# Attention and a gated feed-forward on one core: six banks in pairs become seven single ones, and the turns move

## The chip, the cores and the metric

One core of a Trainium2 chip (trn2). The metric is the device time of one launch in microseconds (us); the time before is 1794.36 us, the median of 3 runs (1794.23 to 1795.19).

## The reference, cut to what matters

16 batches of x (256 channels, 512 positions) go through masked attention of 16 heads of width 16; its result goes through a feed-forward with weights rounded to three levels, and x is added at the end.

```python
Q, K, V = (proj(Wq), proj(Wk), proj(Wv))
att = jnp.einsum('bhqd,bhkd->bhqk', Q, K) * (1.0 / math.sqrt(Dh)) + b[0]
att = att * m + (1.0 - m) * NEG_INF
att = jax.nn.softmax(att, axis=-1)
y = jnp.einsum('bhqk,bhkd->bhqd', att, V)        # then transposed and reshaped
gate, up = jnp.split(jnp.einsum('bsd,hd->bsh', y, ternary_quant(w_gate_up)), 2, axis=-1)
h = rms_norm(jax.nn.silu(gate) * up)
return x + jnp.einsum('bsh,dh->bsd', h, ternary_quant(w_proj))
```

`ternary_quant` takes the mean magnitude of 64 neighbouring weights as a scale and rounds each weight to −1, 0 or 1 times it.

## The kernel before, in words

The kernel has two parts, `attention` (to about 1,053 us) and `feed_forward` (the rest, which the change leaves alone).

**Attention.** For each batch the heads are taken in 4 groups (`NG`) of 4 heads. Scores are computed twice. First with positions of q on the partitions, only to take the maximum of each row (the *max products*, L772, reduced by VectorE at L580); then, two groups later, with positions of k on the partitions (the *scores*, L732), where the maximum comes in as two more rows of the contraction, so that ScalarE can take the exponential straight from the bank (L487). Probabilities times values follow (L783), two units' worth at a time.

**Units.** The order is written out by hand. A batch has 32 *units*, 8 to a group. In unit u all engines do: one pair of max products (two heads, in two halves of TensorE's rows, into two banks), one pair of scores of the group two steps back, and in every other unit four heads' values. Between units stand *turns*, at most one in a unit: a `max` turn transposes a group's maxima (L670), `qk` projects a half of q or k of the next batch (L655), `v` its values (L664), `y` transposes a finished tile of the result (L674). All turns use one bank, `misc`, one after the other, each waiting until the one before is copied out (`after`).

**The ring.** Three places (`RING`) of two banks each are handed round: max pair, score pair, max pair, score pair. `last_user` finds who had a place last, and `slot_free` waits for its maximum or exponential.

**The maxima's way.** After a `max` turn ScalarE copies the result (`copy_max`, L479), GpSimd splits it into two parts (`split_max`, L391 and L393), and the DMA queue of SyncE (SP) spreads it over the rows of q (`load_max`, L294). The scores of that group wait for it (`max_in`).

**SP's queue** is one list, in this order for each batch: maxima of group 3 of the batch before; x of the batch after next; parts of q and k out to memory (`store_parts`, L260) and maxima of groups 0 and 1 between them; q and k of the next batch's groups 0 and 1 back in (`load_qkx`, L269, L270, L275, ten issues a group); maxima of group 2; groups 2 and 3; the finished result (L345); the rounded weights out (L348, L349), for which it waits for all three chunks; the next batch's weights in (`load_w`, L243, L244).

**Rounding the feed-forward's weights** is done beside the attention, three chunks of 128 × 512 a batch: three ScalarE operations a chunk (`cast_w`, L499, in the units of `CAST_AT`), each waiting for all three loads (`wf_in`); sums, scales, limits and comparisons on VectorE (`SUM_AT`, `COMPARE_AT`); four operations on GpSimd (L403 to L409).

Of the kernel before, what the change touches and what calls it, by code (L numbers as in the profile page):

```python
# [55 lines left out]
RING = 3  # L56
RING_SKIP = 2 * NG * UNITS + 2 * 28


def ring_slot(par, unit, side):  # L60

    place = 2 * NG * UNITS * par + 2 * unit + side
    return (place + (place >= RING_SKIP)) % RING


def last_user(batch, par, unit, side):

    slot, back, u, p, s = ring_slot(par, unit, side), 0, unit, par, side
    while True:
        if s == 0:  # L70
            s, u, back = 1, u - 1, back + 1
            if u < 0:
                u, p = u + NG * UNITS, 1 - p
        else:
            s = 0
        if isinstance(batch, int):
            at = NG * UNITS * batch + unit - back
            if at < 0:
                return None
            if (s == 1 and at < 2 * UNITS) or (s == 0 and at >= NG * UNITS * NB):  # L80
                continue
        if ring_slot(p, u, s) == slot:
            return s, back
# [13 lines left out]
def attention(nc, x, mask, wq, wk, wv, b, w_gate_up, w_proj, parts_d, bias_d, y_d, wgu_d, wp_d, gu_n, qk_even, gu_in):  # L97
    with ExitStack() as ctx:
# [63 lines left out]
        qk_copied = sem("qk_copied")  # L162
# [43 lines left out]
        def turns_of(first, last):  # L206

            turns = {}
            for st in range(NG):
                if not (first and st == 0):  # L210
                    turns[UNITS * st] = ("max", st - 1)
            if not last:
                turns.update({3: ("qk", 0), 6: ("qk", 1), 10: ("qk", 2), 13: ("qk", 3), 21: ("v", 0), 27: ("v", 1)})
            if not first:
                turns.update({20: ("y", 0), 23: ("y", 1), 25: ("y", 2), 26: ("y", 3)})
            return turns
# [12 lines left out]
        def _(sp):  # L229
# [48 lines left out]
            def load_qkx(batch, par, g):  # L278

                wait(sp, scored, UNITS * (4 * batch - 2 * NG + g + 1), sp_passed)  # L280
                load_side(par, 0, g)
                load_side(par, 1, g)
                load_bias(batch, par, g)
# [27 lines left out]
            def body(batch, half, par, first, last):  # L311
# [7 lines left out]
                if not last:  # L319
                    for i in (0, 1):  # L320
                        store_parts(batch + 1, 1 - par, i)
                load_max(group, par, 0)
                if not last:
                    for i in (2, 3):
                        store_parts(batch + 1, 1 - par, i)
                load_max(group + 1, par, 1)
# [6 lines left out]
                else:  # L333

                    sp.wait_ge(scored, UNITS * group)
# [32 lines left out]
        def _(pool):  # L368
# [10 lines left out]
            def split_qk(batch, i):  # L379
                slot = i % 2  # L380
                tile = 4 * batch + i
                wait(pool, qk_copied, tile + 1)

# [54 lines left out]
        def _(act):  # L438
# [7 lines left out]
            for i in range(3):  # L446
                act.wait_ge(wt_ready, i + 1)
                act.activation(w_h[:, i, :, :], misc[:, :].rearrange("p (k o) -> p k o", k=CT), ACT.Copy).then_inc(wt_lead, 1)

            def copy_q(batch, i):  # L450
                wait(act, qk_ready, 4 * batch + i + 1)
                wait(act, qk_split, 4 * batch + i - 1)
                act.activation(qk_f[:, i % 2, :], misc[:, :], ACT.Copy).then_inc(qk_copied, 1)

            def lead(batch, i):
                tile = 4 * batch + i
                wait(act, qk_copied, tile + 1)

# [3 lines left out]
            def copy_v(batch, par, i):  # L462
                wait(act, v_ready, 2 * batch + i + 1)
                for k in range(2):
                    act.activation(vx[:, par, 2 * i + k, :, 0:DH],
                                   misc[:, C * k:C * k + C].rearrange("p (h d) -> p h d", d=DH), ACT.Copy).then_inc(v_copied, 1)

            for i in range(4):
                if i < 2:
                    copy_q(0, i)  # L470
                lead(0, i)
            act.wait_ge(v_fill, 2)
            copy_v(0, 0, 0)
            copy_v(0, 0, 1)

            def copy_max(group):
                wait(act, max_turned, group + 1)
                wait(act, max_split, group)
                act.activation(max_f[:, :], misc[0:GH * TT, 0:P], ACT.Copy, scale=1.0 / SHIFT).then_inc(max_copied, 1)  # L479

            def exps(group, j, slot):
                unit = UNITS * group + j
                k, half = j // 2, j % 2
                wait(act, scored, unit + 1)
                if half == 0:
                    wait(act, av_done, TT * (group - 1) + k + 1)
                act.activation(probs[:, k, 2 * half:2 * half + 2, :], ring[slot][:, :, :], ACT.Exp).then_inc(exp_done, 1)  # L487
# [13 lines left out]
            def step(batch, par, st, turns, exp_group, av_group):  # L501
                for j in range(UNITS):
# [4 lines left out]
                    if kind == "max":  # L507
                        copy_max(4 * batch + i)
                    if exp_group is not None:
                        exps(exp_group, j, ring_slot(par, unit, 1))  # L510
                    if kind == "qk":
                        if i < 2:
                            copy_q(batch + 1, i)
                        lead(batch + 1, i)
                    if kind == "v":
                        copy_v(batch + 1, 1 - par, i)
                    if unit == 0 and 3 in turns:
                        lead_x(batch + 1)
                    if turns and unit in CAST_AT:
                        n = CAST_AT.index(unit)  # L520
                        cast_w(batch, n // 3, n % 3)

# [8 lines left out]
            copy_max(4 * NB - 1)  # L531
            for st in range(2):
                step(NB, 0, st, {}, 4 * NB + st - 2, 4 * NB + st - 3)
# [3 lines left out]
        def _(dve):  # L537
# [13 lines left out]
            def rest_of_w(i):  # L551
                dve.wait_ge(wt_lead, i + 1)
                dve.tensor_tensor(w_l[:, i, :, :], misc[:, :].rearrange("p (k o) -> p k o", k=CT), w_h[:, i, :, :],
# [631 lines left out]
```

## Time and profile before

| | |
|---|---|
| median of 3 runs | 1794.36 us |
| profiled execution, its own time | 1795.63 us |
| its span | 1793.8 us |
| TensorE busy (matmuls) | 1581.3 us, 88% |
| VectorE busy | 987.2 us, 55% |
| ScalarE busy | 993.9 us, 55% |
| GpSimd busy | 606.1 us, 34% |
| mean granted TensorE clock | 0.979 |

Busy time is the time in which an engine works on an instruction; matmuls are pipelined, so two that follow at once count once, with their ends. The granted clock is a share of 2.4 GHz, and 0.50 is 1.2 GHz. 1.8 us of the execution's time lie around the span.

### The profile page before, as it was taken

How to read it: one execution, taken by the hardware profiler on the slowest of the kernel's cores; microseconds unless marked ns; L12 is line 12 of the kernel's file. 1: busy time of each engine (PE TensorE's matmuls, PEld its weight loads, DVE VectorE, ACT ScalarE, POOL GpSimd, SP SyncE). 2: the span in 40 equal slices, each digit the busy share in tenths (PEclk: the TensorE clock that was granted, in tenths of full speed). 3: DMA queues.
4: the chain of work that ended last, by engine and by line, in shares of the span. 5: the costliest groups of instructions: out<-in, count | busy, mean ns of one | idle time of the engine just before them, and what ended most of it. 6: DMA issues, size and time to landing. Idle time of an engine off the chain costs nothing. (4 is left out here: it accounts for less than half of the span.)

```text
span 1793.8 us, 27573 instructions
## 1 busy us (share of the span) xinstructions
PE 1581.3 (88%) x8524; PEld 972.0 (54%) x8524; DVE 987.2 (55%) x1197; ACT 993.9 (55%) x1453; POOL 606.1 (34%) x594
## 2 busy tenths in 40 slices
PE   4688888888888888888888779999999999999997
PEld 3333333333333333333333248888888888888886
DVE  1778777877787787778778732232323232323232
ACT  2377777677777777777777673333433333333332
POOL 2334333433443343344333312232323242424221
PEclk9699999999999999999999999999999999999998
DMA  4544344344434443443434331010101010101010
GB/s 138 154 113 144 105 128 149 110 126 128 146 104 131 134 134 101 131 148 113 132 107 128 105 95 47 24 47 24 47 25 47 24 47 25 48 23 47 1 47 24
DMA packets 108240, 159.37 MB, mean 89 GB/s; under 512 B 14576, under 2 KB 46064, under 8 KB 108176
## 3 DMA queue, kind: packets, MB, share of 16 engines
q1 hardware_dynamic: 108176, 158.49, 29.4%
q8 instruction: 43, 0.70, 0.2%
q14 instruction: 21, 0.17, 0.0%
HBM read 100.43 MB, written 56.69 MB: 88 GB/s over the span
## 5 line engine op out<-in xcount | busy, mean ns | idle before, releaser
L580 DVE TENSOR_REDUCE neg_max<-ring 128x2 f32<-128x1024 f32 x512 | 613.1, 1220 | 218.7 <-PE ring L772 218.6
L487 ACT ACTIVATE probs<-ring 128x1024 f32<-128x1024 f32 x512 | 521.6, 1023 | 228.4 <-PE ring L732 226.4
L979 POOL TENSOR_TENSOR ssq<-ssq,sq 128x512 f32<-128x512 f32 x120 | 168.0, 1400 | 451.6 <-ACT sq L1027 451.6
L1055 DVE TENSOR_TENSOR h<-up_ps,silu 128x512 f32<-128x512 f32 x128 | 88.5, 691 | 412.9 <-PE up_ps L1124 344.3
L783 PE MATMUL av_ps<-probs,vx 128*32 128x512 f32 x2048 | 276.6, 612 | 2.0 <-ACT probs L487 2.0
L1025 ACT ACTIVATE hh<-h 128x512 fp32r<-128x512 f32 x128 | 80.9, 632 | 254.2 <-DVE h L1055 254.2
L1124 PE MATMUL gate_ps<-yh,wgu 128*128 128x512 f32 x512 | 199.5, 390 | 1.2 <-POOL power L968 1.2
L1112 PE MATMUL out_ps<-wp,hh 128*128 128x512 f32 x512 | 200.1, 391 | 0.4 <-DVE hl L1059 0.4
L1112 PE MATMUL out_ps<-wp,hl 128*128 128x512 f32 x512 | 199.3, 389 | 0.0
L1124 PE MATMUL gate_ps<-yl,wgu 128*128 128x512 f32 x512 | 199.2, 389 | 0.0
L1124 PE MATMUL up_ps<-yh,wgu 128*128 128x512 f32 x512 | 199.2, 389 | 0.0
L1124 PE MATMUL up_ps<-yl,wgu 128*128 128x512 f32 x512 | 199.2, 389 | 0.0
L386 POOL TENSOR_TENSOR parts<-qk_f,parts 128x512 fp32r<-128x512 f32 x64 | 82.0, 1282 | 342.7 <-ACT parts L460 342.7
L732 PE MATMUL ring<-qk_even 52*128 52x512 f32 x512 | 117.5, 454 | 77.4 <-DVE neg_max L580 76.7
L1019 ACT ACTIVATE silu<-gate_ps 128x512 f32<-128x512 f32 x128 | 76.7, 599 | 195.2 <-PE gate_ps L1124 195.2
L732 PE MATMUL ring<-qk_odd 52*128 52x512 f32 x512 | 114.0, 445 | 69.6 <-DVE neg_max L580 69.0
L772 PE MATMUL ring<-qk_even 50*128 50x512 f32 x512 | 123.6, 485 | 16.1 <-DMA qk_even<-parts_d 15.6
L1059 DVE TENSOR_TENSOR hl<-h,hh 128x512 fp32r<-128x512 f32 x128 | 88.7, 693 | 88.0 <-ACT hh L1025 88.0
L772 PE MATMUL ring<-qk_odd 50*128 50x512 f32 x512 | 120.1, 465 | 1.3 <-DVE neg_max L580 1.3
L732 PEld LDWEIGHTS ring<-qk_even 52*128 52x128 f32 x512 | 49.8, 190 | 124.5 <-DVE neg_max L580 106.8
L732 PEld LDWEIGHTS ring<-qk_odd 52*128 52x128 f32 x512 | 48.3, 186 | 118.2 <-DVE neg_max L580 100.4
L1124 PEld LDWEIGHTS gate_ps<-yh,wgu 128*128 128x128 f32 x512 | 96.1, 188 | 21.9 <-POOL power L968 1.4
(95 smaller groups left out, 2169.2 us busy)
## 6 DMA issues: line engine op xcount, KB each, us to landing
parts_d<-parts SPq DMA_DIRECT2D x128, 256.0 KB
qk_even<-parts_d SPq DMA_DIRECT2D x128, 128.0 KB
qk_odd<-parts_d SPq DMA_DIRECT2D x128, 128.0 KB
xs<-in_x_dram SPq DMA_DIRECT2D x16, 512.0 KB, 3.5
qk_even<-parts_d SPq DMA_DIRECT2D x128, 64.0 KB
wf<-in_L_ffn_w_gate_up_dram SPq DMA_DIRECT2D x32, 256.0 KB, 2.8
qk_odd<-parts_d SPq DMA_DIRECT2D x128, 64.0 KB
y_d<-y_s SPq DMA_DIRECT2D x16, 512.0 KB, 3.0
```

The costliest lines, as they stand in the source:

```text
L386: pool.tensor_tensor(parts[:, slot, 1, :], qk_f[:, slot, :], parts[:, slot, 0, :], ALU.subtract).then_inc(qk_split, 1)
L487: act.activation(probs[:, k, 2 * half:2 * half + 2, :], ring[slot][:, :, :], ACT.Exp).then_inc(exp_done, 1)
L580: dve.tensor_reduce(out=neg_max[:, st_par, :].rearrange("p (o c) -> p c o", o=2)[:, j, :], in_=ring[slot][:, :, :], axis=AX.X, op=ALU.max, ...
L732: last = pe.matmul(ring[slot][:, odd, :], qk[gpar][rows, 1, pair, P * k:P * k + P], qk[gpar][rows, 0, pair, :], start=True, stop=True)
L772: last = pe.matmul(ring[slot][:, odd, :], qk[par][rows, 0, pair, P * q:P * q + P], qk[par][rows, 1, pair, :], start=True, stop=True)
L783: last = pe.matmul(av_ps[32 * h:32 * h + 32, :], vx[:, par, k, GH * g + h, :], probs[:, k, h, :], start=(k == 0), stop=(k == TT - 1), tile ...
L979: pool.tensor_tensor(ssq[:, par, :], ssq[:, par, :], sq[:, f % 2, :], ALU.add).then_inc(ssq_done, 1)
L1025: act.activation(hh[:, f % 2, :], h[:, f % 2, :], ACT.Copy).then_inc(hh_done, 1)
L1055: dve.tensor_tensor(h[:, f % 2, :], up_ps[f % 2][:, :], silu[:, f % 2, :], ALU.mult).then_inc(h_done, 1)
L1059: dve.tensor_tensor(hl[:, f % 2, :], h[:, f % 2, :], hh[:, f % 2, :], ALU.subtract).then_inc(hl_done, 1)
L1112: last = pe.matmul(out_ps[i][:, :], part[:, f % 2, P * i:P * i + P], wp[:, f, :], start=(f == 0 and part is hh), stop=(f == FT - 1 and par ...
L1124: last = pe.matmul(bank[f % 2][:, :], wgu[:, k, col + P * f:col + P * f + P], part[:, par, k, :], start=(k == 0 and part is yh), stop=(k = ...
```

## The change

Instead of three places of two banks and `misc` there are seven places of one bank, `ring[0]` to `ring[6]`, for everything but `av_ps`: each single max product, each single score product, and each turn takes the next one. In a unit the order is max product of the even half, score of the odd, score of the even, max product of the odd, then the turn. After five of the turns a place is skipped, so that a batch uses a whole number of rounds. `bank_free` waits for whatever used the bank last.

Each matmul now counts itself; VectorE reduces 512 columns at a time into one column of `neg_max`, and ScalarE takes the exponential of 512. VectorE's and ScalarE's other work goes between the two halves. The turns move to other units: the maxima's from 0, 8, 16, 24 to the ends of 3, 10, 20, 24. `CAST_AT`, `SUM_AT` and `COMPARE_AT` have other units, too; the three operations of a rounding stay on ScalarE. The semaphore of the copies of q and k is split in two. In the first batch's head the weights' transposes and the first projections have a bank each. SP's list keeps its order.

```diff
-RING = 3
-RING_SKIP = 2 * NG * UNITS + 2 * 28
+RING = 7
+TURNS = {3: ("max", -1), 5: ("qk", 0), 7: ("qk", 1), 10: ("max", 0), 13: ("qk", 2), 15: ("qk", 3), 17: ("v",
+         0), 20: ("max", 1), 21: ("y", 0), 22: ("y", 1), 23: ("y", 2), 24: ("max", 2), 25: ("y", 3),
+         27: ("v", 1)}
+SKIP_AFTER = (5, 7, 13, 15, 17)
+def ring_order():
+    order, place = [], 0
+    for unit in range(NG * UNITS):
+        taken = [("mx", unit, 0), ("sc", unit, 1), ("sc", unit, 0), ("mx", unit, 1)]
+        if unit in TURNS:
+            taken.append(("turn", *TURNS[unit]))
+        for what in taken:
+            order.append((what, place % RING))
+            place += 1
+        place += unit in SKIP_AFTER
...
-        ring = [ctx.enter_context(nc.psum_tensor(f"ring{i}", [P, 2, T], F32)) for i in range(RING)]
+        ring = [ctx.enter_context(nc.psum_tensor(f"ring{i}", [P, T], F32)) for i in range(RING)]
-        misc = ctx.enter_context(nc.psum_tensor("misc", [P, T], F32))
...
-        CAST_AT = [5, 8, 9, 10, 12, 13, 16, 18, 20]
-        SUM_AT = [10, 13, 21]
-        COMPARE_AT = [13, 21, 27]
+        CAST_AT = [4, 5, 6, 11, 12, 15, 16, 19, 25]
+        SUM_AT = [12, 16, 26]
+        COMPARE_AT = [17, 19, 30]
...
-                    turns[UNITS * st] = ("max", st - 1)
-                turns.update({3: ("qk", 0), 6: ("qk", 1), 10: ("qk", 2), 13: ("qk", 3), 21: ("v", 0), 27: ("v", 1)})
-                turns.update({20: ("y", 0), 23: ("y", 1), 25: ("y", 2), 26: ("y", 3)})
...
-                act.activation(probs[:, k, 2 * half:2 * half + 2, :], ring[slot][:, :, :], ACT.Exp).then_inc(exp_done, 1)
+                act.activation(probs[:, k, 2 * half + odd, :], bank[:, :], ACT.Exp).then_inc(exp_done, 1)
...
-                dve.tensor_reduce(out=neg_max[:, st_par, :].rearrange("p (o c) -> p c o", o=2)[:, j, :],
-                                  in_=ring[slot][:, :, :], axis=AX.X, op=ALU.max, negate=True).then_inc(max_done, 1)
+                dve.tensor_reduce(out=neg_max[:, par, c:c + 1], in_=bank[:, :], axis=AX.X, op=ALU.max,
+                                  negate=True).then_inc(max_done, 1)
...
                     if with_max:
-                        slot_free(batch, par, UNITS * st + j, 0)
-                        max_pair(par, st, j)
+                        max_bank(batch, par, st, 2 * j)
                     if exp:
...
                         for odd in (1, 0):
                             rows = slice(HALF * odd, HALF * odd + ROWS)
-                            last = pe.matmul(ring[slot][:, odd, :], qk[gpar][rows, 1, pair, P * k:P * k + P],
-                                             qk[gpar][rows, 0, pair, :], start=True, stop=True)
-                        last.then_inc(scored, 1)
+                            bank_free(batch, ("sc", unit, odd))
+                            pe.matmul(ring[BANK["sc", unit, odd]][:, :], qk[gpar][rows, 1, pair, P * k:P * k + P],
+                                      qk[gpar][rows, 0, pair, :], start=True, stop=True).then_inc(scored, 1)
+                    if with_max:
+                        max_bank(batch, par, st, 2 * j + 1)
                     probs_times_v()
```

How it moves instructions, at the two places that matter below. The first is ScalarE at the start of a batch, up to the first rounding (`wb<-wf`). Before, from the copy of group 3's maxima in unit 0:

```order
L479 ACTIVATE max_f<-misc 16x128 [waits max_split,max_turned]
L92 REGISTER_ALU
L487 ACTIVATE probs<-ring0 128x1024 [waits scored]
L92 REGISTER_ALU
...
L487 ACTIVATE probs<-ring0 128x1024 [waits av_done]
L92 ISA
L92 REGISTER_ALU [waits qk_ready]
L453 ACTIVATE qk_f<-misc 128x512 [waits qk_split]
...
L487 ACTIVATE probs<-ring2 128x1024 [waits scored]
L92 ISA
L92 ISA [waits wf_in]
L499 ACTIVATE wb<-wf 128x512 [waits w_quant]
```

Now, from the last exponential of unit 3 on:

```order
L508 ACTIVATE probs<-ring0 128x512 [waits scored]
L501 ACTIVATE max_f<-ring2 16x128 [waits max_split,max_turned]
L116 ISA
L116 REGISTER_ALU [waits scored]
L508 ACTIVATE probs<-ring4 128x512 [waits av_done]
L116 ISA
L116 ISA [waits wf_in]
L520 ACTIVATE wb<-wf 128x512 [waits w_quant]
L116 REGISTER_ALU
L508 ACTIVATE probs<-ring5 128x512 [waits scored]
```

The first rounding, with its wait for the weight loads, stands in unit 4 instead of unit 5, and between the two exponentials of its unit.

The second is TensorE around the turn of group 1's maxima. Before, at the start of unit 16:

```order
L783 MATMUL av_ps<-probs,vx 32x512 x3
L92 REGISTER_ALU
L92 ISA [waits qk_copied]
L670 MATMUL misc<-ident,neg_max 16x128 [waits max_done]
L772 MATMUL ring1<-qk_even_49 128x512 [waits exp_done]
L772 MATMUL ring1<-qk_even_49 128x512
L92 REGISTER_ALU
L732 MATMUL ring2<-qk_even_49 128x512 [waits max_done]
L732 MATMUL ring2<-qk_even_49 128x512
```

Now, at the end of unit 20 and in unit 21:

```order
L116 ISA [waits exp_done]
L693 MATMUL ring5<-ident,neg_max 16x128 [waits max_done]
L788 MATMUL ring6<-qk_even_49 128x512 [waits exp_done]
L116 REGISTER_ALU
L761 MATMUL ring0<-qk_even_49 128x512 [waits max_done]
L116 ISA
L761 MATMUL ring1<-qk_even_49 128x512 [waits max_done]
L788 MATMUL ring2<-qk_even_49 128x512 [waits exp_done]
L697 MATMUL ring3<-ident,av_s 128x128 [waits av_copied,exp_done]
```

The turn stands nearly five units later, and each product has a wait of its own.

## Rows read from the trace of the kernel before

**Rows 1.** The timeline of TensorE: start, duration, line; turns of group 1's maxima
```profile
139.12 0.28 PE L670 MATMUL misc<-ident,neg_max 128*16 128x128 f32 x1
...
511.17 0.28 PE L670 MATMUL misc<-ident,neg_max 128*16 128x128 f32 x1
...
944.90 0.28 PE L670 MATMUL misc<-ident,neg_max 128*16 128x128 f32 x1
```

**Rows 2.** Busy time of one batch: PE, PEld, DVE, ACT, POOL; clock; DMA
```profile
511.17:572.84 61.67, 52.00 (x329) 22.51 (x325) 47.67 (x55) 44.86 (x62) 24.00 (x26) 1.00 0.42 128
```

**Rows 3.** The timeline of TensorE, units 5 and 6 of a batch and a projection
```profile
547.38 1.07 PE L783 MATMUL av_ps<-probs,vx 128*32 128x512 f32 x8
548.38 0.50 PE L772 MATMUL ring<-qk_even 50*128 50x512 f32 x2
548.72 0.39 PE L732 MATMUL ring<-qk_odd 52*128 52x512 f32 x2
548.95 0.40 PE L772 MATMUL ring<-qk_even 50*128 50x512 f32 x2
550.21 0.50 PE L732 MATMUL ring<-qk_odd 52*128 52x512 f32 x2 [0.85 <-DVE neg_max L580]
550.64 1.06 PE L783 MATMUL av_ps<-probs,vx 128*32 128x512 f32 x8
551.63 0.50 PE L655 MATMUL misc<-xh,w_h 128*128 128x512 f32 x1
...
553.23 0.51 PE L772 MATMUL ring<-qk_even 50*128 50x512 f32 x2
```

**Rows 4.** The timeline of SP's DMA issues in the same batch
```profile
513.28 2.75 SPq L294 DMA_DIRECT2D qk_odd<-max_p  x4
...
524.94 0.61 SPq L275 DMA_DIRECT2D qk_even<-bias_d  x2
528.03 2.72 SPq L294 DMA_DIRECT2D qk_odd<-max_p  x4
...
543.80 0.33 SPq L244 DMA_DIRECT2D wf<-in_L_ffn_w_proj_dram  x1
```

**Rows 5.** DMA issues by line: size, median us from issue to landing
```profile
wf<-in_L_ffn_w_proj_dram SPq DMA_DIRECT2D x16, 256.0 KB, 3.4
```

**Rows 6.** The timeline of ScalarE: exponential, first rounding; a copy from a bank
```profile
549.74 1.01 ACT L487 ACTIVATE probs<-ring 128x1024 f32<-128x1024 f32 x1
550.64 0.62 ACT L499 ACTIVATE wb<-wf 128x512 bf16<-128x512 f32 x1
...
989.02 1.02 ACT L487 ACTIVATE probs<-ring 128x1024 f32<-128x1024 f32 x1 [0.18 <-PE ring L732]
...
992.05 0.59 ACT L492 ACTIVATE av_s<-av_ps 128x512 f32<-128x512 f32 x1
992.53 1.03 ACT L487 ACTIVATE probs<-ring 128x1024 f32<-128x1024 f32 x1
```

**Rows 7.** The timeline of VectorE: a reduction, a copy of k, a scale
```profile
500.40 1.23 DVE L580 TENSOR_REDUCE neg_max<-ring 128x2 f32<-128x1024 f32 x1 [1.89 <-PE ring L772]
501.54 0.68 DVE L570 SCALAR_TENSOR_TENSOR qk_f<-misc,mask_b 128x512 f32<-128x512 f32 x1
502.14 0.16 DVE L601 TENSOR_SCALAR wscale<-wabs 128x8 bf16<-128x8 f32 x1
```

**Rows 8.** The timeline of TensorE in batch 0, at the lower clock
```profile
54.09 0.79 PE L655 MATMUL misc<-xh,w_h 128*128 128x512 f32 x1
...
56.94 0.79 PE L772 MATMUL ring<-qk_even 50*128 50x512 f32 x2
...
75.65 0.80 PE L732 MATMUL ring<-qk_even 52*128 52x512 f32 x2 [3.56 <-DVE neg_max L580]
...
82.36 1.93 PE L783 MATMUL av_ps<-probs,vx 128*32 128x512 f32 x8
```

**Rows 9.** Busy time of two stretches, columns as in rows 2
```profile
76.00:88.00 12.00, 11.76 (x43) 5.64 (x41) 8.82 (x9) 7.74 (x10) 6.62 (x8) 0.50 0.47 127
...
1057.60:1061.00 3.40, 3.28 (x31) 3.28 (x32) 1.88 (x3) 1.86 (x4) 0.07 (x1) 0.52 0.63 202
```

**Rows 10.** The timeline of TensorE in the head: the second weight's transposes, the first projection
```profile
10.52 1.12 PE L646 MATMUL misc<-ident,probs 128*128 128x128 f32 x4 [2.44 <-DVE w_l L553]
...
15.58 0.79 PE L655 MATMUL misc<-xh,w_h 128*128 128x512 f32 x1 [1.41 <-DVE w_l L553]
```

More of the change, by code:

```diff
@@ new lines @@
+TURNS = {3: ("max", -1), 5: ("qk", 0), 7: ("qk", 1), 10: ("max", 0), 13: ("qk", 2), 15: ("qk", 3), 17: ("v",
+         0), 20: ("max", 1), 21: ("y", 0), 22: ("y", 1), 23: ("y", 2), 24: ("max", 2), 25: ("y", 3),
+         27: ("v", 1)}
+TURN_UNIT = {turn: unit for unit, turn in TURNS.items()}
+SKIP_AFTER = (5, 7, 13, 15, 17)
[9 more added lines that the diff above has]
+        place += unit in SKIP_AFTER
+    assert place % RING == 0
+    return order
@@ new lines, with happens, last_user @@
+ORDER = ring_order()
+BANK = dict(ORDER)
+def happens(batch, what):
+    if not isinstance(batch, int):
+        return True
+    if what[0] == "mx":
+        return 0 <= batch < NB
+    if what[0] == "sc":
+        return 2 * UNITS <= NG * UNITS * batch + what[1] < NG * UNITS * NB + 2 * UNITS
+    if what[1] == "max":
+        return 0 <= NG * batch + what[2] < NG * NB
+    return 1 <= batch <= NB - 1 if what[1] == "y" else 0 <= batch < NB - 1
+def last_user(batch, what):
+    at = [w for w, _ in ORDER].index(what)
+    while True:
+        at -= 1
+        if at < 0:
+            at, batch = len(ORDER) - 1, batch - 1
+            if isinstance(batch, int) and batch < 0:
+                return None
+        if ORDER[at][1] == BANK[what] and happens(batch, ORDER[at][0]):
+            return batch, ORDER[at][0]
@@ L195, in attention, with bank_of @@
         w_out = sem("w_out")
-        CAST_AT = [5, 8, 9, 10, 12, 13, 16, 18, 20]
-        SUM_AT = [10, 13, 21]
-        COMPARE_AT = [13, 21, 27]
+        CAST_AT = [4, 5, 6, 11, 12, 15, 16, 19, 25]
+        SUM_AT = [12, 16, 26]
+        COMPARE_AT = [17, 19, 30]
         def turns_of(first, last):
-            turns = {}
-            for st in range(NG):
-                if not (first and st == 0):
-                    turns[UNITS * st] = ("max", st - 1)
-            if not last:
-                turns.update({3: ("qk", 0), 6: ("qk", 1), 10: ("qk", 2), 13: ("qk", 3), 21: ("v", 0), 27: ("v", 1)})
-            if not first:
-                turns.update({20: ("y", 0), 23: ("y", 1), 25: ("y", 2), 26: ("y", 3)})
-            return turns
+            batch = 0 if first else NB - 1 if last else 1
+            return {unit: turn for unit, turn in TURNS.items() if happens(batch, ("turn", *turn))}
+        def bank_of(kind, i):
+            return ring[BANK["turn", kind, i]]
         def bodies(eng, body):
@@ L318, in body @@
                     load_x(batch + 2, par)
-                if not last:
-                    for i in (0, 1):
+                for _, (kind, i) in sorted(TURNS.items()):
+                    if kind == "qk" and not last:
                         store_parts(batch + 1, 1 - par, i)
[L322 to L326, printed above, removed]
+                    elif kind == "max" and i in (0, 1):
+                        load_max(group + i, par, i)
                 if not last:
@@ L381, in split_qk @@
                 tile = 4 * batch + i
-                wait(pool, qk_copied, tile + 1)
+                if i < 2:
+                    wait(pool, q_copied, 2 * batch + i + 1)
+                else:
+                    wait(pool, k_copied, 2 * batch + i - 1)
                 wait(pool, parts_out[slot], 64 * batch + 32 * (i // 2))
@@ L564, in _, with copy_k @@
             dve.tensor_tensor(bias_p[:, 1, :], bias_f[:, 1, :], bias_p[:, 0, :], ALU.subtract).then_inc(bias_step, 1)
-            def copy_k(batch, half, par, i):
+            def copy_k(batch, half, par, i, bank):
                 wait(dve, qk_ready, 4 * batch + i + 1)
@@ L630, in body @@
                     if turns.get(unit, (None,))[0] == "y":
[L631 removed]
+                        y_tile(batch - 1, turns[unit][1], bank_of("y", turns[unit][1]))
             bodies(dve, body)
             for i in range(TT):
[L635 removed]
+                y_tile(NB - 1, i, ring[i])
         @block.tensor
@@ L789, in body @@
                 turns = turns_of(first, last)
-                previous = ("v", batch, 1)
                 for st in range(NG):
-                    previous = step(batch, half, par, st, turns, previous,
-                                    not (first and st < 2), not (first and st < 3), True, first)
+                    step(batch, half, par, st, turns, not (first and st < 2), not (first and st < 3), True, first)
             bodies(pe, body)
-            wait(pe, max_copied, 4 * NB - 1)
-            turn_max(4 * NB - 1, 1)
             for st in range(2):
-                step(NB, NB // 2, 0, st, {}, None, True, True, False)
+                step(NB, NB // 2, 0, st, {TURN_UNIT["max", -1]: ("max", -1)}, True, True, False)
             for k in range((UNITS - AV_LAG) // 2, TT):
```

228 lines of the change are left out of this document (102 added, 126 removed).

## The prediction

> **What bounds the kernel now.** I read first how regular the attention part is. The turn of the second group's maxima comes at 139.12 us in batch 1 and at 944.90 in batch 14 [rows 1]: 805.78 us over 13 batches is 61.98 us a batch, 1.94 for each of 32 units. In one such batch VectorE is busy 47.67 us, ScalarE 44.86 and TensorE 52.00 [rows 2]; none is full, and TensorE's figure counts the ends of its pipelined matmuls. The order of its instructions then tells what holds them. A unit's max products and scores take 0.57 us of its time (548.38 to 548.95), probabilities times values 1.0 (550.64 to 551.63), a projection 1.6 (551.63 to 553.23); and the scores of every other unit start 0.85 us late, waiting for the maximum that empties their double bank [rows 3]. The cycle of two units without a turn is 550.64 − 547.38 = 3.26 us, for about 2.1 us of TensorE's work. So the bound is three places that are handed round whole; that is what the change loosens.
>
> I then read the queue of DMA issues, since the turns move. Its chain in each batch is: maxima of group 1 from 513.28, loads of the next batch's first two groups up to 524.94 + 0.61 = 525.55, a pause, maxima of group 2 from 528.03, two more groups, stores, and at 543.80 the issue of the last weight load for the next batch [rows 4]. It lands 3.4 us later [rows 5], at 547.2. The first rounding, which waits for it on ScalarE, starts at 550.64 [rows 6]: 3.4 us to spare.
>
> **The change part by part.** I count time in a batch from the turn of group 1's maxima, T.
>
> *The maxima, split.* One reduction of 1,024 occupies VectorE for 1.14 us (500.40 to 501.54), an operation of 512 from a bank for 0.60 (501.54 to 502.14) [rows 7]. Two are 1.20, so +0.06 × 512 = +31 us of VectorE's work. *The exponentials, split.* From one of 1,024 to what follows is 0.90 us (549.74 to 550.64), from a copy of 512 out of a bank to what follows 0.48 (992.05 to 992.53) [rows 6]: two are 0.96, +0.06 × 512 = +31 us on ScalarE. Neither is on the path by itself, as both engines stand idle over 13 us a batch. The Trainium skill (VectorE: DVE Perf Modes, the errata section) charges each ScalarE operation from PSUM 172 cycles at 1.2 GHz beside its elements, which would make the split cost 0.143 × 512 = 73 us; the 1.02 us there agrees as a duration, but the distances in the same rows show most of the fixed part overlapped. By that rule ScalarE's work rises by 2.6 us more a batch, and I would add about 1 us a batch.
>
> *TensorE.* The same matmuls, four in alternating row halves where two pairs stood, each with its own wait and increment. No row prices a wait that is already met: between nothing and a whole extra 0.23 us for each product (548.72 to 548.95 for a pair [rows 3]) if the halves no longer run together. I take nothing, since order shows the halves still alternating and the nearest pair follows another without a gap. The Trainium skill (TensorE: Matmul & The Clock Gate, on the cost of the per-tile semaphore tail) puts each further increment at 26 ns: an estimate of 1,024 × 0.026 = 27 us by that page if none were hidden.
>
> *What the seven banks give.* A place comes back after seven products, not after three pairs. Where nothing else waits, VectorE sets the pace. From unit 8 to unit 20 it has 26 × 0.60 = 15.6 us of reductions, six operations of 512 at 0.60 (two copies of k, two sums, two comparisons: 3.6) and the small scales and limits (1.7, estimated), 20.9 in all, and I add 1.9 for the three projections (1.6 us each, against about 1.0 of reductions in store). That is 22.8 for 13 units, 1.75 a unit instead of 1.94.
>
> *Group 1's turn moves from the start of unit 16 to the end of unit 20; the batch's first rounding from unit 5 to unit 4.* The DMA queue's order is kept, so its chain now hangs on a later turn and serves an earlier use. Priced: turn to first issue 513.28 − 511.17 = 2.1 us [rows 1, 4]; 12.3 up to 525.55; 0.1; the pause is gone, as group 2's turn is at unit 24, before the queue comes to it; 543.80 − 528.03 = 15.8; landing 3.4. Sum 33.7 us. ScalarE comes to unit 4's rounding after 15.5 units, 15.5 × 1.75 = 27 us. **It waits 6 to 7 us there in every batch**, with the exponentials behind it; TensorE runs on to unit 6's second score product, whose place an exponential of unit 5 must free, and stops for about 7 us.
>
> *Group 1's maxima, due at unit 24.* From T to the last of the four issues is 2.1 + 2.1 us [rows 4], and by the landing of rows 5 they are there at 7.6; TensorE comes to unit 24 at about 6.2. These 1.4 us cost nothing, because the same engines then wait 6 us for the rounding; if rival 1 holds they are on the path. Group 3's maxima (turn at unit 3, due at unit 8) stand in the queue right behind the weight loads, issued by 33.6 and landed by about 37, while TensorE comes to unit 8 at 33.7 + 6.3 = 40: hidden.
>
> *From the rounding to the next T.* Going through the places by the durations above: ScalarE does rounding, two exponentials, rounding, exponential; TensorE resumes at 1.7 us, projects q's second half from 4.65 and starts unit 8 at 6.3; then 22.8 us for units 8 to 20. T is 29.1 us after the rounding. Period: 33.7 + 29.1 = 62.8 us.
>
> *The clock.* After 3.56 us of idle TensorE [rows 8] the granted clock is 0.50, the level of 1.2 GHz, and stays for 12 us of work; after the hand-over between the two parts it is 0.52 for 3.4 us [rows 9]. A stop of 7 us in each batch should bring that on each time. At that level values take 1.93 us instead of 1.06, a projection 56.94 − 54.09 = 2.85 instead of 1.60, and I put the four products of unit 7 at +0.6 [rows 3, 8]. One of each falls before unit 8: +0.9 + 1.25 + 0.6 = +2.7. Bounds: 0 if the clock stays, +5 if it stays low for 12 us. Period **65.5**.
>
> *Sum.* 14 steps from T to T at 65.5 − 61.98 = 3.5 are +49. Head: the weights' transposes no longer share a bank, so the first projection could start at 10.5 instead of 15.58 [rows 10]; the loads behind it limit that, bounds 0 and −5, taken −2.5. Batch 0's maxima +1. The last batch (no projections) and the last units +2.5. Together +50: 1795.63 + 50 = 1845.6 for the profiled execution, which was 1.3 above the median; for the median **1844 us**. Feed-forward is untouched.
>
> **The rivals.**
> 1. *The chain of loads does not hold.* If the weights land before ScalarE asks, the pace is 1.75 to 1.8 a unit throughout: 56 to 57.6 a batch, −4.4 to −6 × 14, so 1,705 to 1,735 us. For it: VectorE's and ScalarE's idle time in rows 2. Against it: in rows 4 the queue issues one transfer after another with one pause of 2.5 us, and 33.7 against 27 leaves 6 to be wrong by. It decides from a chain under 28 us. 0.12.
> 2. *It holds, but the second leg is shorter and the clock stays up*: 33.5 + 27 = 60.5, −1.5 × 14 − 2, so 1,765 to 1,790. 0.10.
> 3. *It holds and the clock stays up*: 62.8, +0.8 × 14 + 1, about 1,807; from 1,791 to 1,820 with the leg's error. 0.23.
> 4. *Forecast*, 1,820 to 1,872: 0.45.
> 5. *The products of a unit no longer overlap on TensorE, or waits cost it time*: two more 0.23 us a unit on the second leg, +7 us a batch beyond the forecast, about 1,900 and more. 0.10. The change does do what it says: order shows the split on all three engines.
>
> **The numbers.** A measurement here can tell about 0.2% (3.6 us) from no change. Faster is rivals 1 and 2: 0.21 with what of 3 falls below 1,790.8, less what of 2 lies above. Within 0.2%, up to 1,798: 0.06 out of 3. Slower: the rest, 0.73. The range leaves out rival 1 and most of 5, and reaches from 1,778, inside rival 2, to 1,876. Of the cases of one sign alone, slower, the range would be 1,800 to 1,876.
>
> **What would show it.** In the profile after: one rounding a batch that waits for the weight load by 4 to 8 us on ScalarE; a TensorE wait for an exponential of about 7 us once a batch; granted clock 0.5 for some us behind it, so a lower mean in the attention part; the waits of scores for maxima (0.85 us) gone elsewhere; T to T at 65.5. Reductions near 0.68 us and exponentials near 0.59 in mean duration. The prediction is wrong at its root if ScalarE nowhere waits for the weight load, or if T to T is under 61; it is wrong in the clock term alone if T to T is near 63 with the clock at 1.00.

## The result and the profile after

The changed kernel took **1843.28 us** (median of 4 runs, 1841.79 to 1848.17), the kernel before 1794.76 on the same chip (4 runs, 1794.23 to 1795.19): a ratio of 1.0275, 95% interval 1.0255 to 1.0295. The profiled execution has a span of 1842.2 us, 48.4 more than before. One of the six runs of e6 below, the one that was profiled, fell in a slower state (over 1.5% above the fastest), and its ratio leaves that run out.

From the page of the changed kernel: busy time by engine, the slices of TensorE's clock, and the DMA rows for the weight loads (size, median us from issue to landing).

```profile
PE 1662.9 (90%) x8524; PEld 1020.7 (55%) x8524; DVE 986.4 (54%) x1709; ACT 1008.7 (55%) x1965; POOL 604.9 (33%) x594
...
PEclk7699989988998998898899899999999999999999
...
wf<-in_L_ffn_w_proj_dram SPq DMA_DIRECT2D x16, 256.0 KB, 3.3
```

The groups of instructions by line: busy us, mean ns of one, then the engine's idle time ahead of them.

```profile
L604 DVE TENSOR_REDUCE neg_max<-ring 128x1 f32<-128x512 f32 x1024 | 654.7, 683 | 299.0 <-PE ring L788 295.9
L508 ACT ACTIVATE probs<-ring 128x512 f32<-128x512 f32 x1024 | 554.9, 602 | 164.9 <-PE ring L761 161.9 <-PE av_ps L798 2.2
```

The mean durations, 0.683 and 0.602 us, are close to those forecast (0.68 and 0.59), and the engines still stand idle for 299 and 165 us ahead of these groups, nearly all of it waiting for TensorE's products. What TensorE itself waits for starts in SyncE's list; this is the timeline of its issues from one turn of group 1's maxima (at 413.24), to be held against [rows 4].

```profile
415.30 2.75 SPq L315 DMA_DIRECT2D qk_odd<-max_p  x4
...
426.94 0.61 SPq L296 DMA_DIRECT2D qk_even<-bias_d  x2
427.74 2.72 SPq L315 DMA_DIRECT2D qk_odd<-max_p  x4
...
439.86 0.43 SPq L363 DMA_DIRECT2D y_d<-y_s  x1
440.63 1.21 SPq L366 DMA_DIRECT2D wgu_d<-wq  x2
442.02 0.33 SPq L367 DMA_DIRECT2D wp_d<-wq  x1
442.54 0.89 SPq L264 DMA_DIRECT2D wf<-in_L_ffn_w_gate_up_dram  x2
443.62 0.33 SPq L265 DMA_DIRECT2D wf<-in_L_ffn_w_proj_dram  x1
444.06 2.73 SPq L315 DMA_DIRECT2D qk_odd<-max_p  x4
```

The pause that [rows 4] had ahead of group 2's maxima is gone, and the list is issued one item behind the other up to the weight load at 443.62. ScalarE's timeline has the landing:

```profile
447.34 0.63 ACT L520 ACTIVATE wb<-wf 128x512 bf16<-128x512 f32 x1 [8.62 <-DMA wf<-in_L_ffn_w_proj_dram]
447.88 1.07 ACT L508 ACTIVATE probs<-ring 128x512 f32<-128x512 f32 x2
448.83 0.63 ACT L520 ACTIVATE wsign<-wf 128x512 bf16<-128x512 f32 x1
```

And TensorE's has what it costs (start, duration, line; in brackets the idle time ahead and what ended it):

```profile
441.38 0.50 PE L761 MATMUL ring<-qk_odd 52*128 52x512 f32 x1
449.00 0.79 PE L761 MATMUL ring<-qk_odd 52*128 52x512 f32 x1 [7.13 <-ACT probs L508]
...
450.72 1.93 PE L798 MATMUL av_ps<-probs,vx 128*32 128x512 f32 x8
...
455.80 0.49 PE L788 MATMUL ring<-qk_even 50*128 50x512 f32 x1
...
460.41 0.28 PE L693 MATMUL ring<-ident,neg_max 128*16 128x128 f32 x1
```

The stop is that long in every other batch only. In the even batches from 2 to 12 it is 6.4 to 7.2 us; in the odd ones from 3 to 13 it is 2.4 to 3.6 us, and in batch 11 no wait is above 1.03 us. The batch before the one shown is such a one:

```profile
371.33 0.57 PE L761 MATMUL ring<-qk_even 52*128 52x512 f32 x2 [1.03 <-ACT probs L508]
...
383.62 0.79 PE L761 MATMUL ring<-qk_even 52*128 52x512 f32 x1 [2.41 <-ACT probs L508]
```

Between 200 and 900 us the longest waits of TensorE's matmuls in total are these (total, times, longest); before, its scores alone waited 101.6 us for maxima in the same stretch, in 135 waits like the 0.85 of [rows 3], and these are gone.

```profile
PE ring L761 <- ACT probs L508: 56.5, 26, 7.2
PE ring L788 <- ACT probs L508: 6.9, 16, 0.8
```

In the batch shown the clock falls in the stop. These are windows of the changed kernel, with busy time of PE, PEld, DVE, ACT and POOL, then the granted clock:

```profile
442.00:444.00 2.00, 0.00 (x0) 0.00 (x0) 0.60 (x1) 0.00 (x0) 0.00 (x0) 1.00 1.00 284
444.00:446.00 2.00, 0.00 (x0) 0.00 (x0) 0.00 (x0) 0.00 (x0) 0.00 (x0) 0.64 0.93 297
446.00:448.00 2.00, 0.00 (x0) 0.00 (x0) 0.00 (x0) 0.66 (x2) 0.00 (x0) 0.50 0.22 80
...
452.00:454.00 2.00, 2.00 (x9) 0.76 (x6) 0.58 (x1) 1.22 (x4) 1.02 (x1) 0.50 0.00 0
454.00:456.00 2.00, 2.00 (x8) 1.35 (x10) 0.71 (x2) 0.54 (x2) 0.00 (x0) 0.80 0.39 72
```

It is back at 1.00 from 456 on, after about 6 us of work at the lower level. In the odd batch above it is at 0.50 from 374 us on, behind the wait of 1.03 us at 371.33 and ahead of the stop; it is at 1.00 for 2 us and falls again in the stop. The next turn of group 1's maxima is at 478.34. Over all batches these turns run from 87.19 us (batch 0) to 995.96 (batch 14): 64.91 us a batch.

### The profile page after: what moved, and what is told of

The parts are those of the page before. It is cut to its first block and busy times, and to the rows that moved or that the text cites. A ratio compares the mean times of both kernels' runs of the same rounds, so it can differ in the third digit from the quotient of the medians.

```text
span 1842.2 us, 30180 instructions
## 1 busy us (share of the span) xinstructions
PE 1662.9 (90%) x8524; PEld 1020.7 (55%) x8524; DVE 986.4 (54%) x1709; ACT 1008.7 (55%) x1965; POOL 604.9 (33%) x594
## 5 line engine op out<-in xcount | busy, mean ns | idle before, releaser
L604 DVE TENSOR_REDUCE neg_max<-ring 128x1 f32<-128x512 f32 x1024 | 654.7, 683 | 299.0 <-PE ring L788 295.9
L508 ACT ACTIVATE probs<-ring 128x512 f32<-128x512 f32 x1024 | 554.9, 602 | 164.9 <-PE ring L761 161.9
L798 PE MATMUL av_ps<-probs,vx 128*32 128x512 f32 x2048 | 295.4, 651 | 0.8 <-ACT probs L508 0.8
L788 PE MATMUL ring<-qk_even 50*128 50x512 f32 x512 | 203.2, 477 | 41.1 <-DMA qk_even<-parts_d 32.1
L761 PE MATMUL ring<-qk_odd 52*128 52x512 f32 x512 | 179.4, 470 | 58.2 <-ACT probs L508 49.0
L761 PE MATMUL ring<-qk_even 52*128 52x512 f32 x512 | 190.1, 483 | 41.7 <-ACT probs L508 34.4
L788 PE MATMUL ring<-qk_odd 50*128 50x512 f32 x512 | 209.9, 477 | 9.3 <-ACT probs L508 7.1
L788 PEld LDWEIGHTS ring<-qk_even 50*128 50x128 f32 x512 | 86.9, 196 | 168.4 <-issue 56.3
L788 PEld LDWEIGHTS ring<-qk_odd 50*128 50x128 f32 x512 | 90.2, 197 | 147.0 <-ACT probs L508 58.0
L761 PEld LDWEIGHTS ring<-qk_odd 52*128 52x128 f32 x512 | 76.3, 191 | 85.8 <-ACT probs L508 64.9
```

The lines of the kernel that those rows point to most:

```text
L508: act.activation(probs[:, k, 2 * half + odd, :], bank[:, :], ACT.Exp).then_inc(exp_done, 1)
L604: dve.tensor_reduce(out=neg_max[:, par, c:c + 1], in_=bank[:, :], axis=AX.X, op=ALU.max, negate=True).then_inc(max_done, 1)
L761: pe.matmul(ring[BANK["sc", unit, odd]][:, :], qk[gpar][rows, 1, pair, P * k:P * k + P], qk[gpar][rows, 0, pair, :], start=True, stop=True ...
L788: pe.matmul(ring[BANK[what]][:, :], qk[par][rows, 0, pair, P * q:P * q + P], qk[par][rows, 1, pair, :], start=True, stop=True).then_inc(ma ...
L798: last = pe.matmul(av_ps[32 * h:32 * h + 32, :], vx[:, par, k, GH * g + h, :], probs[:, k, h, :], start=(k == 0), stop=(k == TT - 1), tile ...
```

## The experiments

"Rounding" is the first rounding of a batch on ScalarE, which needs the weight load; "leg 1" goes from the turn of group 1's maxima (T) to it, "leg 2" from it to the next T. In the changed kernel leg 1 is 33.4 to 35.0 us from batch 2 to batch 13 (30.8 in batch 1, 31.8 in batch 14, 31.7 in batch 15), and leg 2 is 30.9 to 32.0 at a granted clock of 0.85 to 0.89 in 13 of 14 batches, and 30.3 at 0.93 in the other.

### Is it the chain of loads? The weights earlier in the list

**e2.** The wait for the previous roundings and the weight loads go right behind group 2's maxima:

```diff
                 load_max(group + 2, par, 2)
                 if not last:
+                    wait(sp, w_cast, 3 * CHUNKS * batch + 3 * CHUNKS, sp_passed)
+                    load_w(batch + 1)
                     load_qkx(batch + 1, 1 - par, 2)
 ...
-                if not last:
-                    load_w(batch + 1)
```

> The changed kernel with the next batch's weight loads issued right behind group 2's maxima instead of at the end of SP's list (they then wait for the last rounding of the batch instead of for the rounded weights). Theory A: the rounding waits no more; next in line are group 3's maxima, issued as late as before (33.6 us after the turn, landed at 36 to 37, wanted at about 33.5), so a wait of about 3 us at unit 8 on TensorE; period 59 to 60 us, 1765 to 1775 us. Theory B: the wait goes and the time stays within 10 us of 1843.

Measured: 1765.0 us (4 runs, 1763.44 to 1779.11), ratio to before 0.9854 (0.981 to 0.9898). No rounding between 200 and 900 us waits for a load. One item moved in a list is worth 78 us. TensorE's scores still wait for the loads of maxima, 20.3 us between 200 and 900 us and at most 2.6 us at a time.

**e7.** The same doubt from the other side: the list stays, the roundings move back (first from unit 4 to unit 8):

```diff
-        CAST_AT = [4, 5, 6, 11, 12, 15, 16, 19, 25]
+        CAST_AT = [8, 9, 10, 11, 12, 15, 16, 19, 25]
```

> The changed kernel with the three roundings of chunk 0 in units 8, 9 and 10 instead of 4, 5 and 6; SP's list untouched. Theory A: the weights have landed or nearly so when ScalarE comes to unit 8; what is left is the wait for group 3's maxima at unit 8, about 3 us: as the run with the weight loads issued early, 1765 to 1780 us. Theory B: within 10 us of 1843.

Measured: 1767.53 us (1762.99 to 1770.26), ratio 0.9845 (0.9827 to 0.9862). Supply earlier and demand later come to the same time.

**e8.** The opposite dose: group 3's maxima go ahead of the weight loads, which delays these by 3 us.

```diff
-                if not first:
-                    load_max(group - 1, 1 - par, NG - 1)
 ...
+                    load_max(group + 3, par, NG - 1)
                     load_w(batch + 1)
```

> The changed kernel with group 3's maxima ahead of the weight loads at the end of SP's list, so that the weights are issued about 3.0 us later, and with them the first rounding. Theory A: the period grows by all of it, 64.9 to 67.9 us, 1843 + 14.5 x 3.0 = about 1887 us. Theory B: no change beyond 10 us.

Measured: 1898.47 us (1894.79 to 1902.44), ratio 1.0579 (1.056 to 1.0597), 55 us over the changed kernel. Leg 1 is 36.4 to 39.0 us from batch 2 to batch 13, leg 2 unchanged at 30.7 to 32.0: the delay of the loads goes into the period, which grows by 3.5 us, from 64.9 to 68.4.

**e3.** As e2, and group 3's maxima also ahead of the y and weight stores:

```diff
                     load_qkx(batch + 1, 1 - par, 3)
+                    load_max(group + 3, par, NG - 1)
                 if not first:
                     wait(sp, y_done, 4 * batch, sp_passed)
```

> As the run with the weight loads issued early, and in addition group 3's maxima go ahead of the stores of y and of the rounded weights in SP's list. Theory A: neither the rounding nor unit 8 waits for a transfer; the period is the pace of the engines, 1.75 to 1.8 us a unit, 56.5 to 58 us a batch, 1725 to 1745 us, and the granted clock stays at 1.00 in the steady part. Theory B: within 10 us of 1843.

Measured: **1735.08 us** (1734.13 to 1739.89), ratio **0.9673** (0.9657 to 0.9689): faster than both kernels. T comes at 142.84 us in batch 1 and at 892.25 in batch 14, 57.65 us a batch, 1.80 a unit. The clock did not stay at 1.00 as expected, and the batches at the lower clock are the longer ones. Two batches of e3 in a row, from T to T, columns as above:

```profile
312.54:373.74 61.20, 57.66 (x329) 25.57 (x325) 47.63 (x87) 46.08 (x94) 23.96 (x26) 0.92 0.51 129
373.74:428.37 54.63, 53.87 (x329) 24.78 (x325) 47.36 (x87) 45.61 (x94) 23.91 (x26) 1.00 0.50 145
```

From batch 1 on, the seven periods at 1.00 take 54.5 to 56.0 us, 1.70 to 1.75 a unit, and the six between them, at 0.92 to 0.94, take 58.2 to 61.4.

It falls after shorter waits too (e3's timeline of TensorE; the clock is at 0.50 from 452 us on):

```profile
450.79 0.50 PE L787 MATMUL ring<-qk_odd 50*128 50x512 f32 x1 [1.33 <-ACT probs L507]
452.31 0.88 PE L760 MATMUL ring<-qk_even 52*128 52x512 f32 x2 [1.02 <-ACT probs L507]
...
453.46 1.94 PE L797 MATMUL av_ps<-probs,vx 128*32 128x512 f32 x8
```

**e12.** Is the new list worth anything without the seven places? The kernel before with e3's edits to the list.

> The kernel before with the order of SyncE's list that made the changed kernel 1735 us: the next weights are loaded behind group 2's maxima, and group 3's maxima ahead of the y and weight stores. In the trace of before no rounding waits for the weight loads between 200 and 900 us, and TensorE waits for VectorE's reductions. Theory A (the list binds in the changed kernel only, and the seven places bring the gain once it is out of the way): 1785 to 1800, no change that can be measured. Theory B (the list's order is worth as much in either ring, and the seven places bring nothing): 1735 to 1760.

Measured: 1795.54 us (10 runs, 1790.92 to 1796.76) against 1794.75 (13 runs): ratio 0.9999 (0.9987 to 1.0011). The list alone is worth nothing, the change alone (the places with their split operations, moved turns and moved roundings) costs 2.75%, both together gain 3.3%.

### Does the moved turn cause it?

**e1.** The turn of group 1's maxima goes from unit 20 to unit 17, v's first half from 17 to 20:

```diff
-TURNS = {... 17: ("v", 0), 20: ("max", 1), ...
+TURNS = {... 17: ("max", 1), 20: ("v", 0), ...
```

> The changed kernel with two turns exchanged: group 1's maxima at the end of unit 17, v's first half at the end of unit 20 (before: 20 and 17). Theory A (SP's chain of issues, which starts with group 1's maxima, holds the first rounding): the chain starts 3 units, about 5.2 us, earlier against the rounding, so the period from batch to batch falls from 64.9 to about 59.7 us and the time from 1843 to about 1768 us; the rounding still waits for the weight load, TensorE still stops. Theory B (the smaller operations and their waits slow every unit, and the wait at the rounding is only where slack collects): no change, 1835 to 1850 us.

Measured: 1801.03 us (10 runs, 1794.8 to 1808.69), ratio 1.004 (1.0021 to 1.0059). It gives back 42 us, where the theory had about 75. The period is 61.5 us and the rounding still waits up to 4.4 us, since an earlier start met other waits in the list. From the turn at 264.92 to the rounding at 302.38 it takes 37.5 us and not 34: 3.3 to the first issue instead of 2.1, because ScalarE copies the maxima 1.8 us after the turn, behind a rounding and three exponentials, where in the batch of 413.24 it takes 0.6; 1.6 of waiting for group 2's turn, which stays at unit 24; and 1.6 for the rounded weights that the stores need. I had moved the start of a chain and taken its other inputs as ready.

### What does the clock cost, and can it be kept up?

**e4.** Unit 6's odd score product is issued 30 times more, 7.08 us of narrow work (52 rows) ahead of the stop; its result does not change.

```diff
+                            for _ in range(30 if unit == 6 and odd == 1 else 0):
+                                pe.matmul(ring[BANK["sc", unit, odd]][:, :], ...)
```

> The changed kernel with the odd score product of unit 6 done 30 more times into the same bank before it is counted: about 7 us of matmuls on TensorE in the time in which it otherwise stands still. If the low clock behind the stop is due to the stop and costs 2 to 3 us a batch: granted clock near 1.00 in the steady part, period 62 to 63, about 1805 to 1815 us. If the low clock comes from elsewhere or costs nothing: 1840 to 1855 us.

**e5.** The projection at unit 5 (all 128 rows) is done five times:

```diff
-                for n, (wt, xp, k) in enumerate(passes):
+                for n, (wt, xp, k) in list(enumerate(passes)) * (1 + extra):
```

> The changed kernel with the projection of q's first half (the turn of unit 5, the last work on TensorE before its stop) done five times into the same bank instead of once: 5.6 us more of matmuls with all 128 rows, in the time in which TensorE otherwise stands still. In the run with narrow repeats the granted clock still fell for some 3 us behind the stop and the time rose to 1855. If the stop itself brings the low clock and it costs 2 to 3 us a batch: granted clock near 1.00 behind the rounding, period 62 to 63, about 1805 to 1815 us. If the low clock comes in spite of full-width work or costs nothing: 1840 to 1860 us.

Measured: 1854.54 us (ratio 1.0326, 1.0286 to 1.0367) and 1850.25 us (1.0304, 1.0278 to 1.033). Neither total shows the gain. The legs say why. In e5 leg 2 is 28.9 us in four batches, each with the clock at 1.00 and a long wait of the rounding (5.9 to 8.0 us). In four others, all odd and with a wait of only 4.6 to 5.9 us, leg 2 is 30.9 to 32.6 although the clock is at 0.99 or 1.00: the repeats outlast the stop, which in the odd batches of the changed kernel was 2.4 to 3.6 us. In the other six the clock fell all the same.

**e9.** So the dose was fitted: four repeats in even batches, one in odd ones, none in batch 0.

```diff
-                        project_qk(batch + 1, i, bank)
+                        project_qk(batch + 1, i, bank, (1 if par else 4) if i == 0 and not first else 0)
```

> The changed kernel, in which TensorE repeats the projection of q's first half (unit 5) so that it fits the stop: four times more in even batches (whose rounding waits 7.9 to 8.7 us for the weight loads), once more in odd ones (4.9 to 6.3 us), never in batch 0; the results are the same. In the run with four repeats in every batch, the time from the rounding to the turn of group 1's maxima was 28.9 us in the 4 batches with a granted clock of 1.00 and a long wait, and 31 to 32.5 us where the clock fell or the wait was short; in the changed kernel it is 31.0 to 31.9 us at a clock of 0.86 to 0.93. Theory A (the low clock behind the stop costs 2 to 3 us a batch, and idle time of TensorE is what brings it on): legs of 28.9 us in most even batches, 29 to 30.5 us in odd ones, total 1810 to 1830. Theory B (the leg is set by something else, and the clock falls whatever TensorE does): legs of 31 us or more in most batches, total 1840 to 1850.

Measured: 1836.4 us (1824.94 to 1841.13), ratio 1.022 (1.017 to 1.0271), which overlaps that of the changed kernel and lies between what theory A expected (1810 to 1830) and what theory B did (1840 to 1850). But the legs now fall into three sorts. Windows of e9, each a leg 2, with its length and, behind the five engines, the granted clock:

```profile
189.65:218.77 29.12, 28.85 (x166) 14.43 (x164) 21.84 (x39) 25.31 (x51) 5.89 (x6) 1.00 0.33 100
320.01:348.93 28.92, 26.60 (x155) 12.37 (x153) 21.94 (x39) 25.22 (x51) 5.89 (x6) 1.00 0.33 100
446.87:477.22 30.35, 28.39 (x156) 13.38 (x155) 21.94 (x39) 25.21 (x51) 5.88 (x6) 0.94 0.32 95
121.54:153.25 31.71, 29.17 (x153) 13.47 (x153) 21.24 (x38) 25.30 (x51) 5.87 (x6) 0.89 0.30 93
254.17:286.08 31.91, 29.30 (x154) 13.54 (x154) 21.25 (x38) 25.33 (x51) 5.87 (x6) 0.89 0.30 91
```

Six legs at 1.00 take 28.8 to 29.1 us, six at 0.94 take 30.4, two at 0.89 take 31.7 and 31.9. The changed kernel's own leg 2 belongs to the last sort:

```profile
447.34:478.34 31.00, 28.65 (x154) 13.14 (x154) 21.25 (x38) 25.33 (x51) 5.87 (x6) 0.88 0.31 93
```

So the lower clock costs 1.5 us of leg 2 in its milder form and 2 to 3 in the changed kernel's. What brings it down is not settled: with the stop filled it still fell in 8 of 14 batches, and in e4 it was at 0.50 from 322 to 324 us although TensorE had been busy 2.00, 1.78 and 1.40 us in the three windows of 2 us before. Low clock in leg 1 is free: in the changed kernel it is 0.61 and 0.54 from 372 to 380 us, and that leg takes 34.11 us, the next one, at 1.00 up to the stop, 34.10. There the transfers set the time. In e3, where they do not, both legs are longer in the batches at the lower clock.

### Is the split really hidden?

**e6, e10, e11.** The kernel before, its ring untouched, with both kinds of operation as two of 512 (e6), only the reductions (e10), or only the exponentials (e11):

```diff
+                for o in range(2):
+                    last = act.activation(probs[:, k, 2 * half + o, :], ring[slot][:, o, :], ACT.Exp)
+                last.then_inc(exp_done, 1)
```

> The kernel before, with only the operations split: each pair's maximum as two reductions of 512 and each pair's exponential as two of 512, places, turns and counts untouched. By the distances between operations the split costs 0.06 us of VectorE and of ScalarE each; of it VectorE's is on the path in every other unit (the scores' wait for a maximum), 256 x 0.06 = 15 us, and ScalarE's is hidden: 1800 to 1815 us, ScalarE's busy time up by about 30 us. If each ScalarE operation costs 172 cycles beside its elements: ScalarE's busy time up by about 73 us, and the time somewhat higher, to 1825. If small operations were what makes the changed kernel slow (theory B): 1830 us or more.

> The kernel before, with each reduction of 1024 columns as two of 512 and nothing else changed. Both splits together cost 59 us. TensorE's max products there wait for VectorE's reductions (101.6 us in 700). Theory A (the split of the reductions is what costs, as VectorE frees the place that TensorE waits for later by 0.06 us a pair and 0.6 us more of it in a row): 1825 to 1850. Theory B (the exponentials cost it, through the ring's places that ScalarE holds): 1794 to 1805.

> The kernel before, with each exponential of 1024 columns as two of 512 and nothing else changed. Theory A (the split of the reductions is what costs): 1794 to 1810. Theory B (the exponentials cost it): 1825 to 1850. If both come near 1820 to 1830 the two costs add and neither is hidden: 512 pairs by 0.06 us is 31 us for each engine.

Measured: e6 1853.81 us (median of 6 runs, 1832.26 to 1861.98), ratio 1.0293 (1.0249 to 1.0337); e10 1845.39, 1.0261 (1.0198 to 1.0325); e11 1811.36, 1.0096 (1.0066 to 1.0127). My expectation for e6 was too low by 40 to 50 us. Most of it comes with the split of the reductions. Busy time grew as worked out, by 29.6 us on VectorE in e6 and by 25.7 on ScalarE in e11, but in the old ring the reductions' share is on the path: e10's TensorE waits 0.92 to 1.00 us where [rows 3] have 0.85, and its cycle of two units without a turn takes 500.27 − 496.87 = 3.40 us where [rows 3] have 3.26.

```profile
496.87 0.50 PE L735 MATMUL ring<-qk_even 52*128 52x512 f32 x2 [0.92 <-DVE neg_max L582]
...
500.27 0.49 PE L735 MATMUL ring<-qk_even 52*128 52x512 f32 x2 [1.00 <-DVE neg_max L582]
```

The clock falls too: from 200 to 900 us it is 0.99 before, 0.94 in e10 and 0.98 in e11, and e10's runs go in its order, from 1829.18 us at a mean of 0.971 to 1851.55 at 0.946. The batches of e10, from T to T, show both parts:

```profile
534.93:597.94 63.01, 52.58 (x328) 22.78 (x325) 48.91 (x86) 44.27 (x60) 23.95 (x26) 0.99 0.41 124
...
725.16:793.38 68.22, 58.86 (x329) 25.22 (x325) 49.30 (x87) 45.21 (x62) 23.94 (x26) 0.88 0.40 115
```

Four batches at 0.98 or 0.99 take 63.0 to 63.7 us against 61.67 in [rows 2], 1.3 to 2.0 more; four at 0.88 take 68.0 to 68.2. By these rows I estimate that 20 to 30 of the 50 us would be there at the old clock, and that the rest comes with the lower one. Why the clock falls more in e10 stays open. In the changed ring, with one bank to a place, the split can't be undone, so what it costs there stays open too.

## Why the prediction was right, and where it was not

The forecast was 1844 us, slower at 0.73; measured 1843.28. By its own steps:

- **The chain from T to the rounding: right.** Forecast 33.7 us; the batch shown has 2.06 to the first issue, 12.25 of issues, 0.19, 15.88 to the weight load's issue and 3.72 to the rounding: 34.10. e2, e7 and e8 show that this chain holds the kernel.
- **The wait and the stop: right in the mean, not "in every batch".** Forecast 6 to 7 us of wait; from batch 1 on it is 4.9 to 8.7, in turn shorter and longer, and 6.8 in the mean. TensorE stops 7.13 us at the product that was named, but it stops as long only in the even batches up to 12; in the odd ones from 3 to 13 the stop is at most 3.6 us. The forecast took all batches for alike.
- **The second leg: right to within 1 us.** Forecast 29.1 without the clock term and 31.8 with it; six legs of e9 at full clock take 28.8 to 29.1, those of the changed kernel 30.3 to 32.0. Unit 8 starts 8.5 us after the rounding (9.0 forecast), and units 8 to 20 take 22.5 (22.8).
- **The clock term: its size right, its cause only partly.** +2.7 forecast, 2 to 3 measured. "A stop of 7 us should bring that on" held in the even batches, but shorter waits do it too (the odd batches, e3, e10), and filling the stop does not reliably prevent it (e4, e5, e9).
- **The sum: two terms off, in opposite directions.** T to T is 64.91 where 65.5 was forecast, and the same turns of before give (944.90 − 76.38) / 14 = 62.04; the steps are worth 14 × 2.87 = 40.2 us, not 49. The two ends were put at +1 together and measure +8.2. T of batch 0 comes 10.8 later, of which 5 × 1.94 = 9.7 is only T's new place, so +1.1 (forecast −1.5); what follows batch 14's T is 2.7 shorter where the new place alone would make it 9.7, so +7.0 (forecast +2.5). Half of that is batch 15, which still waits 6.34 us for its weights: 60.4 us from T to T against 56.8 before. Each of the two misses, 8.8 and 7.2 us, would have shown alone; together they leave 1.6. That the total came out so close is luck; the sign and the rough size are not.
- **"The split is hidden": not shown, and false in the ring of before,** where it costs 50 us for the reductions, lower clock included, and 17 for the exponentials. In the changed kernel leg 1 has room for it, since everything there waits for transfers, and leg 2 was worked out with reductions at 0.60 each and came out so. In e3 the periods at full clock, 54.5 to 56.0 us, are no longer than rival 1's 56 to 57.6, which counted the reductions at 0.60 each; so nothing there points to a further cost of the split. That its mean is 57.65 goes with the periods at the lower clock.
- **Per-product waits: nothing, as taken.** Where no wait falls between them, the four products of a unit take 0.67 us, from 439.12 to the next turn at 439.79; as two pairs they took 0.66 before, from 505.49 to 506.15. These are the rows, before and then after:

```profile
505.49 0.50 PE L772 MATMUL ring<-qk_odd 50*128 50x512 f32 x2
...
506.15 1.07 PE L783 MATMUL av_ps<-probs,vx 128*32 128x512 f32 x8
...
439.12 0.50 PE L788 MATMUL ring<-qk_even 50*128 50x512 f32 x1
...
439.79 0.50 PE L678 MATMUL ring<-xh,w_h 128*128 128x512 f32 x1
```

The 26 ns that the Trainium skill (TensorE: Matmul & The Clock Gate, on the cost of the per-tile semaphore tail) gives for each further increment would, as an estimate, add 0.05 us to a unit; the rows show 0.01. Nor did the 73 us appear that the prediction worked out from the 172 cycles of the Trainium skill (VectorE: DVE Perf Modes, the errata section): in e11 the same split adds 25.7 us to ScalarE's busy time, and two exponentials in the row at 447.88 give way to the next operation after 0.95 us, 0.48 each.
- **Rival 1 was real.** "The chain of loads does not hold" was priced at 1,705 to 1,735; with the list mended e3 takes 1735.08, at the slow end of it, although its clock is at 0.92 to 0.94 in every other batch. What spoke against it here was the list alone.

## What to carry over

Here the deeper ring only moved the bound to the next thing that is handed out in order. Before loosening buffers, walk the list of DMA issues from the event that starts it to the first use of its last item, with the new places of both; here that sum of five durations was right to 0.4 us in the batch shown and decided the sign. Where such a chain holds, try to reorder the list by due time (weight loads, then group 3's maxima, then the stores): that turned a loss of 2.75% into a gain of 3.3%, though the same order was worth nothing in the old ring.

## What I had not expected of the hardware

- Two operations of 512 in place of one of 1,024 on VectorE cost the old kernel 50 us for 29 us of added busy time, with the granted clock down from 0.99 to 0.94. One of its falls, at about 533 us, comes right behind a wait of 1.13 us, hardly longer than the usual ones.
- The clock fell to 0.50 in e4 behind 7 us of uninterrupted narrow products and two waits of 0.31 and 0.51 us. Busy time alone, as the profile counts it, did not tell when it would fall.
- In e9 leg 2 takes 28.8 to 29.1, 30.4, or 31.7 to 31.9 us, with nothing between: the low clock came there in two sizes.
